# Line passes: one increment a step instead of two, and a filler matmul of 384 columns instead of 448

## The chip, the cores and the metric
The kernel runs on one Trainium2 chip, on 8 cores. Each core works on 4 of the 32 images, and the cores do not talk to each other while they compute. The time is the device time of the slowest core in microseconds (us). On each core TensorE (PE; its weight loads are PEld), VectorE (DVE), ScalarE (ACT), GpSimd (POOL) and SyncE (SP, which here issues DMAs) run their own instruction streams and wait for each other through semaphores.

## The reference
The input x has 32 images of 32 channels of 56 by 56. Four blocks are added to it, each on a normalised x:

```
x = x + _L0_conv_ref(_gn(x), ...)   # 3x3 convolution, rank 4 mix
x = x + _L1_conv_ref(_gn(x), ...)   # two Mamba scans over 56*56 tokens
x = x + _L2_conv_ref(_gn(x), ...)   # 5x5 depthwise convolution
x = x + _L3_conv_ref(_gn(x), ...)   # four line passes
```

Only the last block is touched. It walks over the lines of the image, down, up, right and left. Each new line needs the finished one before it:

```
def _scan_fwd(slices, w, b):
    def step(carry, s):
        new = s + jax.nn.relu(conv1d(carry, w, b))
        return (new, new)
```

`conv1d` is a 9-tap convolution along the line that mixes all 32 channels. The pass back (`_scan_bwd`) keeps the first and the last line and makes the ones between. The passes have 55, 54, 55 and 54 steps, 218 in all, and none of them can start before the one ahead of it is done.

## The kernel before
The stages ahead (the first convolution, the two scans, the depthwise convolution and the normalisations) fill the span up to about 918 us. `part_spatial` holds the rest.

A line is laid out as 128 partitions (32 channels times `Q` = 4 places within a block) by 56 columns (`STEP`: 14 blocks `QB` of the line times 4 images `B`). `ROWS_T` holds all lines for the passes down and up, `COLS_T` the same data turned for the passes right and left. `PASSES` lists buffer, first line, direction and steps of the four passes, `BASE[p]` the steps ahead of pass p, and n counts the steps through all four.

The kernel writes the step as a maximum. With s the old line and c the convolution without bias, s + relu(c + b) = max(s, s + b + c). For step n:

- ScalarE has made `BIASED` = s + b some time before (`add_bias`, L1913), and signals `s_pre`.
- TensorE has put this slice into PSUM bank `CV[n % 2]` with a matmul against the identity `eye`, for each half of the output partitions (`put_slice`, L1825). This is done one step ahead, behind the band matmuls of step n - 1.
- TensorE waits for `s_line` (line n - 1 ready) and adds the convolution: three bands (the own block, the one before and the one after) times two halves of 64 output partitions, L1864. These are six matmuls in the source. In float32 each becomes two instructions, so the trace has twelve a step.
- VectorE waits for `s_cv`, takes the maximum of the bank and the old line, writes the line in place and signals `s_line` (L2014).
- Behind the bands of step n TensorE issues the slice of step n + 1 and then a filler: `keep_warm`, L1813, a bfloat16 matmul of zeros into a bank that nobody reads. The order in its queue is: bands, slice, filler, bands, slice, filler.

The two halves of a band lie in different columns of TensorE's array; a half's last band is the one with `band == 1`.

After the second pass the image is turned (`ROWS_T` to `COLS_T`) in four groups of blocks, `TURN_GROUPS`, each as soon as its lines are ready: ScalarE copies 16 pieces a group (L1928), and of the last group half; VectorE copies the other half (L2019). After the fourth pass the same is done to make `OUT` (ScalarE L1940, VectorE L2023), GpSimd adds `X3BC` for the first three groups (L1806) and VectorE for the last (L2027), and one DMA stores the result. The third group of each, (2, 6), needs 47 of the pass's 54 lines. Between passes two and three TensorE issues 12 fillers of 512 columns.

Of the kernel before, what the change touches and what calls it, by code (L numbers as in the profile page):

```python
# [30 lines left out]
P = 128  # L31
# [1638 lines left out]
HALF_M = P // 2  # L1670

TURN_GROUPS = ((10, 14), (6, 10), (2, 6), (0, 2))

WARM_WIDTHS = (448,)
WARM_X3 = 24
WARM_ROWS = 12

# [3 lines left out]
def part_spatial(nc, I, X2, R, bank, fixed, projection, depthwise, out):  # L1681
# [6 lines left out]
    with ExitStack() as ctx:  # L1688
# [44 lines left out]
        s_cv = M.sem("line_conv_done")  # L1733
# [17 lines left out]
        def quarter(k):  # L1751
            return slice(C * k, C * (k + 1))
# [8 lines left out]
        def turn_piece(i, j, group):  # L1761
            lo, hi = group
            src = ROWS_T[quarter(j), :].rearrange("p (hb i wb b) -> p i hb wb b", i=Q, wb=QB, b=B)[:, i, lo:hi]
            to = COLS_T[quarter(i), :].rearrange("p (wb j hb b) -> p j hb wb b", j=Q, hb=QB, b=B)[:, j, lo:hi]
            return to, src
# [14 lines left out]
        with nc.Block() as block:  # L1780
            @block.sync
            def _(sp):
                for t, name in later_loads:
                    sp.dma_start(t[:, :], I[name]).then_inc(s_ld, 16)
                sp.wait_ge(s_zero, 1)
                for p in range(4):
                    for j in range(Q):
                        sp.dma_start(wr[quarter(j), p, j * C:(j + KR) * C], I["wr"][p]).then_inc(s_ld, 16)

                sp.wait_ge(s_sum, len(TURN_GROUPS))  # L1790
                sp.dma_start(outg, OUT[:, :]).then_inc(s_st, 16)
                sp.wait_ge(s_st, 16)
# [15 lines left out]
            @block.tensor  # L1808
            def _(pe):
                def keep_warm(n, width=512):  # L1810

                    for _ in range(n):
                        nc.tensor.matmul(IDLE[:, 0:width], warm[:, 0:P], warm[:, 0:width], start=True, stop=True)  # L1813

                def put_slice(p, k):

                    if p == 2 and k == 1:
                        keep_warm(12)
                        pe.wait_ge(s_turn, len(PIECES) * (len(TURN_GROUPS) - 1) + HALF_PIECES)
                        pe.wait_ge(s_turn2, HALF_PIECES)  # L1820
                    at = (PASSES[p][1] + k * PASSES[p][2]) * STEP
                    n = BASE[p] + k
                    pe.wait_ge(s_pre, n)
                    for m0 in range(0, P, HALF_M):
                        nc.tensor.matmul(CV[n % 2][m0:m0 + HALF_M, 0:STEP], eye[:, m0:m0 + HALF_M],  # L1825
                                         BIASED[:, p % 2, at:at + STEP], start=True, stop=False)

                def average(n, step):

                    if step == 0:  # L1830
                        pe.wait_ge(s_aggr, B * (n + 1))
                    else:
                        pe.wait_ge(s_step, 3 * (n + 1))
                    for j in range(Q):
                        nc.tensor.matmul(VA[quarter(j), B * step:B * (step + 1)], eyeq[:, :],  # L1835
                                         var[:, n, :] if step else mv[:, n, :, 0], start=True, stop=True).then_inc(s_avg, 1)

                average(0, 0)
                depthwise.tensor_rows(pe, D_REST[0], 1, 4)
                average(0, 1)  # L1840
                depthwise.tensor_rows(pe, D_REST[0], 2, 4)
                depthwise.tensor_rows(pe, D_REST[0], 3, 4)
                depthwise.tensor_rows(pe, D_REST[1], 0, 1)

                pe.wait_ge(s_zero, 2)
                keep_warm(WARM_X3)
                average(1, 0)
                average(1, 1)
                keep_warm(WARM_ROWS)

                pe.wait_ge(s_ld, 16 * n_later)
                pe.wait_ge(s_rows, B)
                put_slice(0, 1)
                for p, (buf, first, way, steps) in enumerate(PASSES):
                    for k in range(1, steps + 1):
                        n = BASE[p] + k
                        if n > 1:
                            pe.wait_ge(s_line, n - 1)
                        at = (first + (k - 1) * way) * STEP
                        for band, lo, hi in ((0, 0, QB), (-1, 1, QB), (1, 0, QB - 1)):  # L1860

                            for m0 in range(0, P, HALF_M):
                                w = wr[:, p, (Q - Q * band) * C + m0:(Q - Q * band) * C + m0 + HALF_M]
                                ins = nc.tensor.matmul(CV[n % 2][m0:m0 + HALF_M, lo * B:hi * B], w,  # L1864
                                                       buf[:, at + (lo + band) * B:at + (hi + band) * B],
                                                       start=False, stop=(band == 1))
                                if band == 1:
                                    ins.then_inc(s_cv, 1)
                        if k < steps:
                            put_slice(p, k + 1)  # L1870
                        elif p < 3:
                            put_slice(p + 1, 1)
                        for width in WARM_WIDTHS:
                            keep_warm(1, width)
# [68 lines left out]
            def _(v):  # L1943
# [63 lines left out]
                for p, (buf, first, way, steps) in enumerate(PASSES):  # L2007
                    for k in range(1, steps + 1):
                        at = (first + k * way) * STEP
                        row = buf[:, at:at + STEP]  # L2010
                        n = BASE[p] + k
                        v.wait_ge(s_cv, P // HALF_M * n)

                        nc.vector.tensor_tensor(row, CV[n % 2][:, 0:STEP], row, ALU.max).then_inc(s_line, 1)  # L2014
                    if p == 1:
                        v.wait_ge(s_line, BASE[2])
                        for i, j in PIECES[:HALF_PIECES]:
                            to, src = turn_piece(i, j, TURN_GROUPS[-1])
                            nc.vector.tensor_copy(to, src).then_inc(s_turn2, 1)  # L2019
# [143 lines left out]
```

## Time and profile before

| | |
|---|---|
| time, median of 3 | 1134.59 us |
| the three times | 1134.0, 1134.59, 1149.69 us |
| the profiled execution | 1134.63 us, span of its slowest core 1132.8 us |
| spans of the 8 cores | 1124.9 to 1132.8 us |
| line passes on that core | first band matmul 918.6 us, last maximum 1119.1 us |
| busy of the span | PE 76%, DVE 71%, ACT 68%, POOL 65% |

The shares of busy time are means over very different stages. In the scans DVE, POOL and ACT are all near full; in the line passes PE alone is, and the DMA engines are idle. The change lies in the line passes only, so its worth is read there: which of the engines' chains ends last in a step.

### The profile page before, as it was taken

To read this page: it belongs to the slowest core of one execution; us is meant where nothing else is said; L and a number is where in the kernel's file an instruction comes from. 1 tells how busy PE (TensorE), PEld (TensorE's weight loads), DVE (VectorE), ACT (ScalarE), POOL (GpSimd) and SP (SyncE) were. 2 spreads that over 40 slices of the span, in tenths; PEclk is the share of its full clock that TensorE was granted. 3 is DMA by queue.
4 is the path that set the end of the run, shared out by engine and by line. 5 is a ranking of instruction groups with operands and counts; after the bars stand their busy time and mean duration, and the time that the engine had idled before them with its cause. 6 is when DMAs were issued, how large, how long until landed. Compare 5 with 4: busy or idle time off the path is not lost. (4 is left out here: it accounts for less than half of the span.)

```text
span 1132.8 us, 19333 instructions; the slowest of 8 cores (1124.9 to 1132.8 us)
## 1 busy us (share of the span) xinstructions
PE 863.1 (76%) x6733; PEld 357.3 (32%) x6733; DVE 802.1 (71%) x914; ACT 772.0 (68%) x1766; POOL 732.4 (65%) x494
## 2 busy tenths in 40 slices
PE   0999757767768777877766877777677879999995
PEld 0444211211122122212211222122122347766773
DVE  4254159899998999899899999999987642222222
ACT  1156668778887887787788778877853278654275
POOL 5100149999999999999999999999997200000001
PEclk9999757767778787888988888796777989999998
DMA  6700178877887777786788777877671100000001
GB/s 151 162 20 1 35 173 179 182 166 173 178 182 168 173 175 172 169 179 157 176 181 180 163 173 173 179 170 171 153 184 27 24 1 2 3 2 2 3 2 58
DMA packets 45364, 136.60 MB, mean 121 GB/s; under 512 B 12792, under 2 KB 18802, under 8 KB 45010
## 3 DMA queue, kind: packets, MB, share of 16 engines
q1 hardware_dynamic: 45266, 135.36, 53.1%
q8 instruction: 53, 0.87, 0.3%
q14 instruction: 45, 0.37, 0.1%
HBM read 107.81 MB, written 16.11 MB: 109 GB/s over the span
## 5 line engine op out<-in xcount | busy, mean ns | idle before, releaser
L1181 DVE TENSOR_TENSOR_SCAN a_arena<-k_pair,a_arena 128x898 f32<-128x898 f32 x224 | 449.0, 2018 | 28.4 <-ACT k_pair L1058 18.0
L713 POOL TENSOR_TENSOR a_arena<-a_arena 128x896 f32<-128x896 f32 x223 | 428.2, 1932 | 15.2 <-PE k_bank L875 10.5
L1058 ACT ACTIVATE k_pair<-a_arena,a_a_neg 128x448 f32<-128x448 f32 x448 | 265.1, 625 | 9.4 <-DVE a_arena L1181 9.1
L861 PE MATMUL k_bank<-a_B,a_sel 96*128 96x448 bf16 x224 | 100.5, 449 | 151.6 <-ACT a_BS L1030 88.4
L1167 DVE TENSOR_TENSOR a_arena<-k_bank,a_arena 128x896 f32<-128x896 f32 x140 | 150.6, 1076 | 16.9 <-PE k_bank L861 14.8
L1250 POOL TENSOR_TENSOR a_arena<-a_BS,a_arena 128x896 f32<-128x896 f32 x84 | 149.1, 1775 | 0.9 <-DMA a_arena<-dd_scratch 0.9
L1806 POOL TENSOR_TENSOR d_OUT<-d_OUT,d_X3BC 128x896 f32<-128x896 f32 x3 | 6.3, 2086 | 220.9 <-ACT d_OUT L1940 220.9
L875 PE MATMUL k_bank<-a_arena,k_ksel 128*32 128x448 f32 x896 | 130.5, 664 | 18.1 <-POOL a_arena L713 15.6
L861 PEld LDWEIGHTS k_bank<-a_B,a_sel 96*128 96x128 bf16 x224 | 23.9, 107 | 288.0 <-ACT a_BS L1030 154.2
L247 PE MATMUL k_bank<-a_arena 96*128 96x448 f32 x168 | 68.9, 566 | 31.5 <-DMA a_arena<-a_arena 30.7
L1813 PE MATMUL k_bank<-d_warm 128*128 128x448 bf16 (+1 forms) x266 | 92.3, 376 | 0.0
L1487 PE MATMUL k_bank<-k_X,k_w_d 64*64 64x208 f32 (+7 forms) x414 | 85.0, 382 | 0.0
L312 ACT ACTIVATE k_X<-a_XH 32x112 f32<-32x112 f32 x112 | 45.3, 404 | 51.7 <-DVE a_XH L357 49.2
L2014 DVE TENSOR_TENSOR d_ROWS_T<-k_pair,d_ROWS_T 128x56 f32<-128x56 f32 x109 | 23.6, 217 | 77.3 <-PE k_pair L1864 77.3
L2014 DVE TENSOR_TENSOR d_COLS_T<-k_pair,d_COLS_T 128x56 f32<-128x56 f32 x109 | 23.6, 217 | 76.8 <-PE k_pair L1864 76.8
L1825 PE MATMUL k_pair<-d_BIASED,d_eye 128*64 128x56 f32 x872 | 63.4, 224 | 0.9 <-ACT d_BIASED L1913 0.9
L1864 PE MATMUL k_pair<-d_COLS_T,d_wr 128*64 128x52 f32 (+1 forms) x1308 | 60.9, 228 | 0.0
L1864 PE MATMUL k_pair<-d_ROWS_T,d_wr 128*64 128x52 f32 (+1 forms) x1308 | 60.9, 228 | 0.0
L811 PE MATMUL k_bank<-a_arena,a_w_dtp 128*128 128x448 f32 x56 | 50.7, 1009 | 6.3 <-DVE a_arena L1135 6.3
L352 DVE TENSOR_TENSOR a_arena<-k_bank,a_arena 128x448 f32<-128x448 f32 x28 | 17.3, 624 | 53.5 <-PE k_bank L247 53.5
L1864 PEld LDWEIGHTS k_pair<-d_COLS_T,d_wr 128*64 128x64 f32 x1308 | 46.9, 137 | 21.8 <-DVE d_COLS_T L2014 21.6
L1864 PEld LDWEIGHTS k_pair<-d_ROWS_T,d_wr 128*64 128x64 f32 x1308 | 46.9, 137 | 21.7 <-DVE d_ROWS_T L2014 21.7
(196 smaller groups left out, 1452.5 us busy)
## 6 DMA issues: line engine op xcount, KB each, us to landing
a_arena<-c_scratch SPq DMA_DIRECT2D x224, 224.0 KB, 5.6
a_arena<-dd_scratch SPq DMA_DIRECT2D x108, 448.0 KB, 7.6
dd_scratch<-a_arena SPq DMA_DIRECT2D x28, 448.0 KB, 2.5
a_arena<-a_XH SPq DMA_DIRECT2D x112, 56.0 KB, 6.5
a_arena<-a_arena SPq DMA_DIRECT2D x12, 232.0 KB, 5.4
a_arena<-a_arena SPq DMA_DIRECT2D x12, 174.0 KB, 4.0
a_arena<-dd_scratch SPq DMA_DIRECT2D x8, 224.0 KB, 7.2
a_arena<-cw_scratch SPq DMA_DIRECT2D x4, 392.0 KB, 8.4
```

What stands on the lines that cost most here:

```text
L247: ins = nc.tensor.matmul(CV[u % 3][:, 0:CHW], wconv[:, kw, :], stv[:, i, c * ROWS:(c + 1) * ROWS, kw:kw + W], start=(kw == 0), stop=(kw == 2))
L713: eng.tensor_tensor(HC[:, gu % 4, :, :], CS[:, g % C_SLOTS, gu % HALF_UNITS, :].unsqueeze(1).to_broadcast([P, DG, T]), HS[:, gu % UNITS_M, ...
L861: nc.tensor.matmul(BK[:, 0:T], sel[:, u, :], B3[:, k % 2, :], start=True, stop=True).then_inc(s_bsp, 1)
L875: ins = nc.tensor.matmul(Y[C * q:C * (q + 1), 0:T], ssum[:, :], HC[:, gu % 4, q % DG, :], start=False, stop=(pair % NG == NG - 1))
L1058: ins = nc.scalar.activation(decays(gu, dg), DDB[:, k % 2, br * DG + dg, 0, :], ACT.Exp, scale=a_neg[:, a:a + 1])
L1167: nc.vector.tensor_tensor(DB[:, gu % DB_SLOTS, :, 1:], BK[:, 0:T].unsqueeze(1).to_broadcast([P, DG, T]), DDB[:, k % 2, br * DG:(br + 1) * ...
L1181: nc.vector.tensor_tensor_scan(h, pairs[gu % 2][:, DA_AT:DA_AT + DG * T1], b, 0.0, ALU.mult, ALU.add).then_inc(s_scan, 1)
L1250: nc.gpsimd.tensor_tensor(DB[:, gu % DB_SLOTS, :, 1:], row.unsqueeze(1).to_broadcast([P, DG, T]), DDB[:, k % 2, br * DG:(br + 1) * DG, 1, ...
L1487: ins = nc.tensor.matmul(to[:, :, w0 * B:w1 * B], w_d[src, t, dst], rhs[:, :, (w0 + band) * B:(w1 + band) * B], start=(n == 0), stop=(n == ...
L1813: nc.tensor.matmul(IDLE[:, 0:width], warm[:, 0:P], warm[:, 0:width], start=True, stop=True)
L1825: nc.tensor.matmul(CV[n % 2][m0:m0 + HALF_M, 0:STEP], eye[:, m0:m0 + HALF_M], BIASED[:, p % 2, at:at + STEP], start=True, stop=False)
L1864: ins = nc.tensor.matmul(CV[n % 2][m0:m0 + HALF_M, lo * B:hi * B], w, buf[:, at + (lo + band) * B:at + (hi + band) * B], start=False, stop ...
```

## The change
The band matmuls signal VectorE once a step and not once for each of the two halves, and VectorE counts accordingly. The filler at the end of each step has 384 columns instead of 448. The fillers of 512 columns ahead of the passes and between the second and third stay.

```
-WARM_WIDTHS = (448,)
+WARM_WIDTHS = (384,)
...
                                 ins = nc.tensor.matmul(CV[n % 2][m0:m0 + HALF_M, lo * B:hi * B], w,
                                                        buf[:, at + (lo + band) * B:at + (hi + band) * B],
                                                        start=False, stop=(band == 1))
-                                if band == 1:
-                                    ins.then_inc(s_cv, 1)
+                        ins.then_inc(s_cv, 1)
...
-                        v.wait_ge(s_cv, P // HALF_M * n)
+                        v.wait_ge(s_cv, n)
```

No instruction changes its place. TensorE's queue in the fourth pass, before: bands from `wr` and `COLS_T`, slice from `BIASED` and `eye`, filler from `warm`; two rows of one line differ in their waits.

```order
 L1864 MATMUL k_pair<-d_COLS_T,d_wr 64x52 x4
 L1825 MATMUL k_pair<-d_BIASED,d_eye 64x56 [waits d_bias_added]
 L1825 MATMUL k_pair<-d_BIASED,d_eye 64x56
 L1813 MATMUL k_bank<-d_warm 128x448
 L1864 MATMUL k_pair<-d_COLS_T,d_wr 64x56 [waits d_line_ready]
```

The same place after:

```order
 L1864 MATMUL k_pair<-d_COLS_T,d_wr 64x52 x4
 L1825 MATMUL k_pair<-d_BIASED,d_eye 64x56 [waits d_bias_added]
 L1825 MATMUL k_pair<-d_BIASED,d_eye 64x56
 L1813 MATMUL k_bank<-d_warm 128x384
 L1864 MATMUL k_pair<-d_COLS_T,d_wr 64x56 [waits d_line_ready]
```

Only the filler's width differs; VectorE's queue is the same but for the number that it waits for.

## Rows read from the trace of the kernel before

**Rows 1.** The page: busy tenths in 40 slices, and the chain by engine and line.

```profile
PE   0999757767768777877766877777677879999995
...
DVE  4254159899998999899899999999987642222222
...
PEclk9999757767778787888988888796777989999998
DMA  6700178877887777786788777877671100000001
...
PE 17%; DVE 2%; ACT 2%; issue 0%; ACTq 0%; DVEq 0%
PE k_pair L1864 9%; PE k_bank L1813 6%; PE k_pair L1825 2%; ACT d_OUT L1940 1%; DVE d_X L1971 1%; ACT d_COLS_T L1928 1%; DVE d_bst L1976 1%; DVE d_X L1967 0%; PE k_bank L1487 0%; DVE d_mv L1948 0%; PE k_pair L1835 0%; DVE d_OUT L2027 0%; ACTq L1780 0%; ACT d_BIASED L1913 0%; ACT d_lvar L1880 0%
```

**Rows 2.** Windows: start, end, length, busy us by engine (instructions), clock, DMA.

```profile
core 7: us, PE busy (x) PEld busy (x) DVE busy (x) ACT busy (x) POOL busy (x), PEclk, DMA share, GB/s
100.00:200.00 100.00, 69.22 (x232) 23.08 (x234) 52.40 (x55) 71.07 (x155) 46.54 (x34) 0.72 0.49 113
421.00:440.00 19.00, 15.07 (x93) 5.43 (x93) 17.42 (x13) 14.71 (x34) 17.86 (x14) 1.00 0.80 171
...
920.00:940.00 20.00, 20.00 (x381) 14.19 (x377) 4.76 (x22) 19.88 (x53) 0.00 (x0) 1.00 0.01 2
```

**Rows 3.** Order of time, one ordinary step of the first pass.

```profile
start us, us, engine line op out<-in xcount [idle before <-releaser]
...
935.76 0.56 PE L1864 MATMUL k_pair<-d_ROWS_T,d_wr 128*64 128x56 f32 x12
...
936.09 0.23 PE L1864 MATMUL k_pair<-d_ROWS_T,d_wr 128*64 128x52 f32 x2
936.15 0.29 PE L1825 MATMUL k_pair<-d_BIASED,d_eye 128*64 128x56 f32 x4
...
936.37 0.36 PE L1813 MATMUL k_bank<-d_warm 128*128 128x448 bf16 x1
936.39 0.22 DVE L2014 TENSOR_TENSOR d_ROWS_T<-k_pair,d_ROWS_T 128x56 f32<-128x56 f32 x1 [0.69 <-PE k_pair L1864]
936.66 0.14 PEld L1864 LDWEIGHTS k_pair<-d_ROWS_T,d_wr 128*64 128x64 f32 x2 [0.20 <-DVE d_ROWS_T L2014]
```

**Rows 4.** Order of time, the start of the third pass.

```profile
1020.36 0.33 PE L1825 MATMUL k_pair<-d_BIASED,d_eye 128*64 128x56 f32 x4 [0.92 <-ACT d_BIASED L1913]
...
1020.62 0.36 PE L1813 MATMUL k_bank<-d_warm 128*128 128x448 bf16 x1
1020.91 0.20 PEld L1864 LDWEIGHTS k_pair<-d_COLS_T,d_wr 128*64 128x64 f32 x4 [0.20 <-issue]
```

**Rows 5.** Order of time, the last step of the first pass.

```profile
967.38 0.56 PE L1864 MATMUL k_pair<-d_ROWS_T,d_wr 128*64 128x56 f32 x12
...
967.76 0.31 PE L1825 MATMUL k_pair<-d_BIASED,d_eye 128*64 128x56 f32 x4
...
968.01 0.22 DVE L2014 TENSOR_TENSOR d_ROWS_T<-k_pair,d_ROWS_T 128x56 f32<-128x56 f32 x1 [0.69 <-PE k_pair L1864]
968.01 0.36 PE L1813 MATMUL k_bank<-d_warm 128*128 128x448 bf16 x1
968.30 0.20 PEld L1864 LDWEIGHTS k_pair<-d_ROWS_T,d_wr 128*64 128x64 f32 x4 [0.20 <-DVE d_ROWS_T L2014]
```

**Rows 6.** Order of time in the scans: a matmul that signals VectorE alone.

```profile
523.67 0.58 PE L861 MATMUL k_bank<-a_B,a_sel 96*128 96x448 bf16 x1
...
524.29 1.09 DVE L1167 TENSOR_TENSOR a_arena<-k_bank,a_arena 128x896 f32<-128x896 f32 x1 [0.35 <-PE k_bank L861]
```

**Rows 7.** Groups by form, 1016.2 to 1020.3 us; then the same fillers in order of time.

```profile
L1813 PE MATMUL k_bank<-d_warm 128*128 128x512 bf16 x12 | 2.8, 380 | 0.0
...
1016.67 2.76 PE L1813 MATMUL k_bank<-d_warm 128*128 128x512 bf16 x12
```

**Rows 8.** Order of time, the end of the second pass.

```profile
1010.74 9.10 ACT L1928 ACTIVATE d_COLS_T<-d_ROWS_T 32x224 f32<-32x224 f32 x24 [7.89 <-DVE d_ROWS_T L2014]
...
1016.82 0.22 DVE L2014 TENSOR_TENSOR d_ROWS_T<-k_pair,d_ROWS_T 128x56 f32<-128x56 f32 x1 [0.69 <-PE k_pair L1864]
```

**Rows 9.** Order of time, the end of the fourth pass.

```profile
1112.81 0.22 DVE L2014 TENSOR_TENSOR d_COLS_T<-k_pair,d_COLS_T 128x56 f32<-128x56 f32 x1 [0.69 <-PE k_pair L1864]
...
1119.13 0.22 DVE L2014 TENSOR_TENSOR d_COLS_T<-k_pair,d_COLS_T 128x56 f32<-128x56 f32 x1 [0.69 <-PE k_pair L1864]
...
1113.06 13.42 ACT L1940 ACTIVATE d_OUT<-d_COLS_T 32x224 f32<-32x224 f32 x24 [4.32 <-DVE d_COLS_T L2014]
```

**Rows 10.** Waits before L1864 in 918:1010 and 1020.5:1112.7, then before all of L2014.

```profile
  DVE d_ROWS_T L2014: 20.3, 101
...
  DVE d_COLS_T L2014: 20.2, 101
  issue: 0.2, 1
...
  PE k_pair L1864: 154.0, 218
```

## The prediction
> **What bounds the kernel now.** I read the slices of the page first. The line passes are the last fifth of the span; from the 34th to the 39th PE is at 9, DVE at 2, the DMA engines at 0 and the granted clock at 9 tenths [rows 1]. The windows are sharper: in 920 to 940 us PE is busy for all 20.00 us at clock 1.00 and DVE for 4.76 us [rows 2]. A busy PE is no proof that PE is the bound, since its matmul ends are modelled and one of its lines is a filler. So next comes the chain that ended last. It gives 17% of the span to PE and 2% each to DVE and ACT; L1864 (the band matmuls) has 9%, L1813 (the filler) 6%, L1825 (the next step's bias slice) 2% [rows 1]. Already here the filler stands on the chain, between two steps.
>
> One step, read from the order of time [rows 3]: the band matmuls start at 935.76, the slice of the next line at 936.15, the filler at 936.37, VectorE's maximum at 936.39 for 0.22 us, the next bands at 936.66. The period is 0.90 us, and over the seven steps from 1112.81 to 1119.13 it is 6.32 / 7 = 0.903 us [rows 9]. Two chains go round in that time, and each has to be costed:
>
> VectorE's chain: bands, the increments, maximum, increment, bands. The maximum ends at 936.39 + 0.22 = 936.61 and the bands start 0.05 us later. TensorE's own chain: bands, slice, filler, bands, with 936.66 - 936.37 = 0.29 us from the start of the filler to the next bands.
>
> Which ends last? The trace answers in two places. At 1020.62 us the filler runs when the line that the next bands need has been ready for over three microseconds (the maximum of 1016.82, [rows 8]), and still the bands start at 1020.91, again 0.29 us after it; the profile puts that wait to "issue", to nothing that it shows [rows 4]. So 0.29 us after a 448-column filler is the earliest that bands can start. At the turn into the second pass the slice takes a little longer (0.31 us for its four matmuls, not 0.29), and its filler starts at 968.01, 0.63 after the bands at 967.38 and not 0.61, while the maximum starts in its usual place, 0.63 after the bands. It ends at 968.23, and the next bands start at 968.30, 0.07 us behind it and 0.29 behind the filler [rows 5]. VectorE was early by some 0.02 us and it gained nothing: the filler sets the start. In the ordinary step the two chains agree to about 0.01 us, so both have to become shorter for the step to become shorter.
>
> **Part one, the increments.** Before, the last matmul of each half signals; after, only the very last does. VectorE needs the last anyway, so on paper no waiting goes. But the row shows a cost: the last pair ends at 936.09 + 0.23 = 936.32 and the maximum starts at 936.39, 0.07 us later [rows 3]. Where one matmul signals alone, at 523.67 + 0.58 = 524.25, VectorE starts at 524.29, 0.04 us later [rows 6]. The difference, 0.03 us (0.02 to 0.05 with the rounding of four numbers), I take as the price of the second of two increments that fall due together. VectorE's chain falls from 0.903 to about 0.87 us (0.853 to 0.883). PE issues the same matmuls, and the wait for s_cv only changes its number, so nothing is queued anew.
>
> The Trainium skill, "TensorE: Matmul & The Clock Gate", section "The cost: per-tile semaphore tail", says that increments of concurrent tiles are written one after the other, at 26.3 ns each, and that one on the last matmul is enough because matmuls complete in order. By that figure VectorE's chain would fall to 0.877 us, level with the filler's chain below, and the sum would be 5.4 us in place of 5.5.
>
> **Part two, the filler.** 64 columns fewer. Twelve fillers of 512 columns one behind the other take 2.76 us, of which the last's own 0.38 us is no spacing: 2.38 / 11 = 0.216 us each, 0.42 ns a column at the full clock [rows 7]. So 64 columns are 0.027 us, and TensorE's chain falls from 0.903 to 0.876 us. The other pieces of this chain (0.39 us bands, 0.22 us slice) issue at the engine's own pace and do not change. The row's lower bound on this term is zero (if what follows the filler were a fixed wait for the engine to drain from its start); against it stands that the slice, whose matmuls have 56 columns, is followed by the filler after 0.22 us from its first of four, and the 448-column filler holds the next load for 0.29 us, so the hold grows with the columns.
>
> **Sum for a step.** The later of 0.876 and 0.87: the filler's chain, by a hair. A step saves 0.027 us. If the increment is worth only 0.02, VectorE's chain at 0.883 is later and a step saves 0.020.
>
> **How many steps count.** Not all 218. At 1010.74 ScalarE starts copying what line 47 of the second pass released, after 7.89 us idle, and works until the third pass can start at 1020.36; the last seven steps lie beside that [rows 4, 8]. At the end it is the same: ScalarE starts at 1113.06 after 4.32 us idle and has 13.42 us of copies, while the last maximum was at 1119.13 [rows 9]. A faster step there makes line 54 ready earlier, and nobody waits for it. So the path holds the gaps between steps up to these two points: 101 waits of the bands for VectorE in 918 to 1010 us, and 101 and one "issue" in 1020.5 to 1112.7 us [rows 10]. The latter too has a filler ahead of it. That is 203 times 0.027 = 5.5 us. The two maxima that release ScalarE come 0.03 us early on top: 0.06 us. ScalarE's earlier copies have slack: it was idle for 7.89 and 4.32 us when those last groups came, and 16 lines less 0.43 us leave it nearly all of that. Its bias lines are far ahead too, but for the first of passes two and four, whose lateness of 0.02 us [rows 5] stays as it is. Sum: 5.5 us.
>
> The profiled execution took 1134.63 us beside a span of 1132.8 us, and the median shown is 1134.59, so the two scales agree. 1134.6 - 5.5 = **1129.1 us**, half a per cent faster. A measurement of this kernel tells about 2% from no change, so this counts as within 2%.
>
> **Rivals.**
> 1. VectorE's chain is the only bound and the filler not. Then all of the increment counts: 203 times 0.03 to 0.036 is 6.1 to 7.3 us, 1127.3 to 1128.5 us. For it: the bands always start about 0.05 us behind the maximum's end. Against it: the 0.29 us without any wait for VectorE [rows 4], and the 0.07 us at the pass boundary [rows 5].
> 2. The change doesn't do what it says: the time between matmul end and VectorE's start is no cost of two increments but of this place (a column half, a PSUM bank), and stays 0.07 us. Then VectorE's chain stays at 0.903 and the shorter filler only waits: 0 to 2 us, 1132.6 to 1134.6 us. For it: [rows 6] is another matmul form, 96 rows on 128 columns. Against: that is the only ground.
> 3. The clock falls. The filler is there to keep TensorE at work, and a step's filler share goes from 187 ns of 903 (448 columns at 0.42 ns) to 160 of 876. If that were too little, the line passes would run like the stretch of 100 to 200 us, whose granted clock was 0.72, between the levels of 1.2 and 2.4 GHz [rows 2]. TensorE's chain, 0.876 us all at its own pace, would be 0.876 / 0.72 = 1.22 us, and 203 steps would cost 203 times 0.31 = 64 us: 1199 us, slower than before. It becomes a loss as soon as the mean clock of the line passes falls under 0.876 / 0.903 = 0.97. Against it: in 421 to 440 us the clock stood at 1.00 with PE busy for 15.07 of 19.00 us, well under the line passes' share, and this change takes 3 points of a step's 100 from the filler and shortens the step too [rows 2].
>
> **Chances.** My forecast, a step shorter by 0.020 to 0.027 us, 1129 to 1131: 0.74. Rival 1: 0.08. Rival 2: 0.12. Rival 3: 0.03. The remaining 0.03 are for something that I don't see in the stages ahead of the line passes, which the change doesn't touch. The range is 1126.0 to 1133.5 us: it takes in the forecast, rival 1, the upper half of rival 2's gains, and about a microsecond of spread below (two of the three times shown lie 0.6 us apart). Faster by over 2% needs 23 us, over 0.11 us for each of 203 steps, more than both edits together hold: 0.01. Within 2%: 0.95. Slower by over 2%: 0.04, rival 3 and its milder forms.
>
> **What would show it.** Each step on its own: period 0.876 us between maxima; the filler of 384 columns starts 0.61 us after the bands as before, and the bands 0.265 us after it and not 0.29; the maximum starts 0.04 us after the last band matmul's end, 0.59 to 0.60 after the bands' start; from the end of the maximum to the bands 0.05 to 0.06 us, a shade more than before, since the filler and not VectorE is the later one. VectorE's idle time ahead of L2014 falls from 154.0 us for 218 [rows 10] to about 148 us. ScalarE's idle ahead of the last copies shrinks by about 0.4 us. Clock 1.00 in each window from 920 us on. A period of 0.867 with the bands exactly 0.05 behind the maximum would be rival 1; a maximum still 0.07 us behind the matmuls rival 2; a window under 1.00 rival 3. I would be wrong at the root if the filler's hold of 0.29 us were not to scale with its columns.

## The result

The changed kernel took 1130.73 us, median of 21 runs, against 1135.63 us for the kernel before, also 21 runs. The ratio is 0.9958 with a 95% interval of 0.9943 to 0.9974: 0.4% faster, or about 4.8 us (3.0 to 6.5). The forecast was 5.5 us less and 1129.1 us. Beside one experiment it was timed again: 0.9965 (0.9942 to 0.9989). The medians of both kernels hold a few executions in which a whole die ran at a lower clock; the ratios leave those out.

In the page of the changed kernel the filler's share of the chain that ended last has gone from 6% to 5% [rows 1]:

```profile
PEclk9989858867878778787898887787867889999998
...
PE k_pair L1864 9%; PE k_bank L1813 5%; PE k_pair L1825 2%; ACT d_OUT L1939 1%; DVE d_X L1970 1%; ACT d_COLS_T L1927 1%; DVE d_bst L1975 1%; DVE d_X L1966 0%; ACT d_ROWS_T L1902 0%; PE k_bank L1487 0%; DVE d_mv L1947 0%; PE k_pair L1835 0%; ACT d_BIASED L1912 0%; DVE d_OUT L2026 0%; ACT d_lvar L1879 0%
```

The same step as in [rows 3], in order of time. Line numbers from L1867 on are one lower than before, since the diff takes a line out.

```profile
935.07 0.56 PE L1864 MATMUL k_pair<-d_ROWS_T,d_wr 128*64 128x56 f32 x12
...
935.46 0.29 PE L1825 MATMUL k_pair<-d_BIASED,d_eye 128*64 128x56 f32 x4
935.67 0.22 DVE L2013 TENSOR_TENSOR d_ROWS_T<-k_pair,d_ROWS_T 128x56 f32<-128x56 f32 x1 [0.66 <-PE k_pair L1864]
...
935.68 0.34 PE L1813 MATMUL k_bank<-d_warm 128*128 128x384 bf16 x1
935.94 0.43 PEld L1864 LDWEIGHTS k_pair<-d_ROWS_T,d_wr 128*64 128x64 f32 x12 [0.17 <-DVE d_ROWS_T L2013]
935.94 0.56 PE L1864 MATMUL k_pair<-d_ROWS_T,d_wr 128*64 128x56 f32 x12
...
936.55 0.22 DVE L2013 TENSOR_TENSOR d_ROWS_T<-k_pair,d_ROWS_T 128x56 f32<-128x56 f32 x1 [0.66 <-PE k_pair L1864]
```

From maximum to maximum it is 0.88 us, VectorE's idle time ahead of each 0.66 in place of 0.69. The maximum now starts ahead of the filler (0.60 after the bands) and not behind it (0.63). From the filler to the next bands it is 935.94 - 935.68 = 0.26 us; that was 0.29. From the end of the maximum, 935.89, to the bands it is still 0.05 us.

The third pass starts as in [rows 4], with a wait for nothing that the profile shows, 0.26 us behind the filler:

```profile
1018.36 0.33 PE L1825 MATMUL k_pair<-d_BIASED,d_eye 128*64 128x56 f32 x4 [1.07 <-ACT d_BIASED L1912]
...
1018.62 0.34 PE L1813 MATMUL k_bank<-d_warm 128*128 128x384 bf16 x1
...
1018.88 0.43 PEld L1864 LDWEIGHTS k_pair<-d_COLS_T,d_wr 128*64 128x64 f32 x12 [0.17 <-issue]
```

The two places where steps stop to count, in answer to [rows 8] and [rows 9]: ScalarE's idle time in brackets ahead of the third group of copies was 7.89 and 4.32 us. Behind them VectorE's waits, for [rows 10]: before the bands, up to the turn and from the third pass on, then the sum ahead of all 218 maxima.

```profile
1008.75 1.62 ACT L1927 ACTIVATE d_COLS_T<-d_ROWS_T 32x224 f32<-32x224 f32 x4 [7.48 <-DVE d_ROWS_T L2013]
...
1108.12 0.22 DVE L2013 TENSOR_TENSOR d_COLS_T<-k_pair,d_COLS_T 128x56 f32<-128x56 f32 x1 [0.66 <-PE k_pair L1864]
1108.37 13.40 ACT L1939 ACTIVATE d_OUT<-d_COLS_T 32x224 f32<-32x224 f32 x24 [3.89 <-DVE d_COLS_T L2013]
...
1114.26 0.21 DVE L2013 TENSOR_TENSOR d_COLS_T<-k_pair,d_COLS_T 128x56 f32<-128x56 f32 x1 [0.66 <-PE k_pair L1864]
...
  DVE d_ROWS_T L2013: 17.6, 101
...
  DVE d_COLS_T L2013: 17.5, 101
  issue: 0.2, 1
...
  PE k_pair L1864: 148.5, 218
```

TensorE's granted clock was full in a stretch of the first pass and through most of the last two. Windows of the same core: start, end, length, busy us by engine (instructions), clock, DMA.

```profile
920.00:940.00 20.00, 20.00 (x391) 14.68 (x390) 4.86 (x23) 19.90 (x55) 0.00 (x0) 1.00 0.01 3
1022.00:1100.00 78.00, 78.00 (x1517) 57.12 (x1514) 19.25 (x89) 36.66 (x117) 2.09 (x1) 1.00 0.01 3
```

The seven steps from 1108.12 to 1114.26 take 6.14 / 7 = 0.877 us each. ScalarE's copies still take 13.4 us and still end the kernel, so those seven steps are 0.18 us shorter and nothing on the path gains by it. From the first band matmul to the end of the span it was 1132.8 - 918.6 = 214.2 us and is 1128.4 - 919.2 = 209.2 us: 5.0 us went out of the part that was forecast to lose 5.5. The rest, up to 918 us, is the same code and scatters by more than that: the cores' spans are 1124.9 to 1132.8 us before and 1120.6 to 1128.4 us after.

### The profile page after: what moved, and what is told of

It reads as the page before. It is cut to its first block and busy times, and to the rows that moved or that the text cites. A ratio compares the mean times of both kernels' runs of the same rounds, so it can differ in the third digit from the quotient of the medians.

```text
span 1128.4 us, 19326 instructions; the slowest of 8 cores (1120.6 to 1128.4 us)
## 1 busy us (share of the span) xinstructions
PE 858.9 (76%) x6726; PEld 358.7 (32%) x6733; DVE 797.3 (71%) x914; ACT 772.5 (68%) x1766; POOL 733.1 (65%) x494
## 5 line engine op out<-in xcount | busy, mean ns | idle before, releaser
L875 PE MATMUL k_bank<-a_arena,k_ksel 128*32 128x448 f32 x896 | 133.9, 680 | 9.0 <-POOL a_arena L713 6.3
L1487 PE MATMUL k_bank<-k_X,k_w_d 64*64 64x208 f32 (+7 forms) x414 | 90.4, 401 | 0.0
L1813 PE MATMUL k_bank<-d_warm 128*128 128x384 bf16 (+1 forms) x263 | 85.5, 352 | 0.3 <-issue 0.2
L1864 PE MATMUL k_pair<-d_COLS_T,d_wr 128*64 128x52 f32 (+1 forms) x1308 | 60.9, 228 | 0.0
L1864 PE MATMUL k_pair<-d_ROWS_T,d_wr 128*64 128x52 f32 (+1 forms) x1308 | 60.9, 228 | 0.0
L1487 PEld LDWEIGHTS k_bank<-k_X,k_w_d 64*64 64x64 f32 (+1 forms) x414 | 39.3, 161 | 54.6 <-issue 53.6
L247 PEld LDWEIGHTS k_bank<-a_arena 96*128 96x128 f32 x168 | 33.3, 203 | 66.4 <-issue 61.0
```

Source lines behind the costliest of these rows:

```text
L247: ins = nc.tensor.matmul(CV[u % 3][:, 0:CHW], wconv[:, kw, :], stv[:, i, c * ROWS:(c + 1) * ROWS, kw:kw + W], start=(kw == 0), stop=(kw == 2))
L875: ins = nc.tensor.matmul(Y[C * q:C * (q + 1), 0:T], ssum[:, :], HC[:, gu % 4, q % DG, :], start=False, stop=(pair % NG == NG - 1))
L1487: ins = nc.tensor.matmul(to[:, :, w0 * B:w1 * B], w_d[src, t, dst], rhs[:, :, (w0 + band) * B:(w1 + band) * B], start=(n == 0), stop=(n == ...
```

## The experiments

**Each half of the change alone.** The theory on record was two chains of the same length; then either edit by itself must do nothing. One increment with the old filler:

```
-WARM_WIDTHS = (384,)
+WARM_WIDTHS = (448,)      # of the changed kernel
```

> One increment a step, filler still 448 columns. Two-chain theory (TensorE's own chain with the filler and VectorE's chain both took 0.903 us before): the filler still holds the bands for 0.29 us, so the period stays at 0.903 us; the maximum starts 0.05 us after the last band matmul and not 0.07, and the gap between the end of the maximum and the bands grows from 0.05 to about 0.08 us. Time as before, ratio 0.999 to 1.001. Rival, VectorE's chain alone is the bound: period 0.877 us, time as the changed kernel, ratio 0.995.

Measured: 1136.83 us, ratio 0.9993 (0.9965 to 1.0021); VectorE idle for 154.0 us ahead of its 218 maxima, as before. One step in order of time:

```profile
940.45 0.22 DVE L2013 TENSOR_TENSOR d_ROWS_T<-k_pair,d_ROWS_T 128x56 f32<-128x56 f32 x1 [0.69 <-PE k_pair L1864]
...
940.46 0.36 PE L1813 MATMUL k_bank<-d_warm 128*128 128x448 bf16 x1
940.75 0.43 PEld L1864 LDWEIGHTS k_pair<-d_ROWS_T,d_wr 128*64 128x64 f32 x12 [0.20 <-DVE d_ROWS_T L2013]
...
941.35 0.22 DVE L2013 TENSOR_TENSOR d_ROWS_T<-k_pair,d_ROWS_T 128x56 f32<-128x56 f32 x1 [0.69 <-PE k_pair L1864]
```

VectorE is done at 940.67 and the bands start at 940.75, 0.08 us later, where it had been 0.05. They start 0.29 behind the filler. The 0.03 us that VectorE gained it now waits. Rival 1 of the prediction is out. The profile still puts the wait down to VectorE: of two releasers it can name only the one with a semaphore.

The other half, the filler of 384 columns with both increments:

```
-WARM_WIDTHS = (448,)
+WARM_WIDTHS = (384,)      # of the kernel before
```

> Two increments a step, filler of 384 columns. Two-chain theory: VectorE's chain still takes 0.903 us (the maximum 0.07 us after the last band matmul, bands 0.05 us after the maximum), the bands now start 0.29 us after the filler although it would release them after 0.265. Time as before, ratio 0.999 to 1.001. Rival, the filler alone is the bound: period 0.877 us, ratio 0.995.

Measured: 1136.64 us, ratio 0.9991 (0.9964 to 1.0018).

```profile
940.03 0.34 PE L1813 MATMUL k_bank<-d_warm 128*128 128x384 bf16 x1
940.05 0.22 DVE L2014 TENSOR_TENSOR d_ROWS_T<-k_pair,d_ROWS_T 128x56 f32<-128x56 f32 x1 [0.69 <-PE k_pair L1864]
940.32 0.43 PEld L1864 LDWEIGHTS k_pair<-d_ROWS_T,d_wr 128*64 128x64 f32 x12 [0.20 <-DVE d_ROWS_T L2014]
...
940.95 0.22 DVE L2014 TENSOR_TENSOR d_ROWS_T<-k_pair,d_ROWS_T 128x56 f32<-128x56 f32 x1 [0.69 <-PE k_pair L1864]
```

The filler would release the bands after 0.26 us, but they start 0.29 behind it, 0.05 behind VectorE: its chain alone is 0.90 us. Summed over the 218 maxima VectorE's idle time is 153.7 us. The intervals of the two times reach about 3 us to each side and could hide part of the gain; the idle times, 154.0 and 153.7 us beside 154.0 before and 148.5 after, leave no room for it. So each edit is worth nothing by itself, and the two together 4.8 us.

**The filler's hold by its columns.** In the changed kernel:

```
-WARM_WIDTHS = (384,)
+WARM_WIDTHS = (512,)
```

> One increment, filler of 512 columns. If the filler's hold on the next bands is its columns at 0.42 ns plus a fixed part, it is 0.265 + 128 x 0.42 ns = 0.318 us after the filler's start, and the period 0.61 + 0.318 = 0.930 us, with the bands 0.10 us behind the maximum's end. Rival, a hold that does not grow above 448 columns: 0.903 us.

Measured, one execution: 1141.66 us, VectorE idle 159.6 us ahead of its maxima.

```profile
940.46 0.39 PE L1813 MATMUL k_bank<-d_warm 128*128 128x512 bf16 x1
940.78 0.43 PEld L1864 LDWEIGHTS k_pair<-d_ROWS_T,d_wr 128*64 128x64 f32 x12 [0.23 <-DVE d_ROWS_T L2013]
...
941.38 0.22 DVE L2013 TENSOR_TENSOR d_ROWS_T<-k_pair,d_ROWS_T 128x56 f32<-128x56 f32 x1 [0.71 <-PE k_pair L1864]
```

The hold is 0.32 us, with 448 columns 0.29, with 384 0.26: it grows by about 0.03 us for 64 columns. The 108 steps from the first maximum of the first pass to the last of the second are finer: 94.7, 97.5 and 100.4 us with 384, 448 and 512 columns, so 0.026 and 0.027 us a step for 64 columns, as the prediction took it.

**Below 384 columns.** The same line with (256,), and with no filler in the steps at all, ():

> One increment, filler of 256 columns. Two-chain theory: VectorE's chain now sets the step. From the changed kernel's rows it is 0.877 us or within a few ns below, since there too the bands came 0.05 us behind the maximum, so the period stays at 0.87 to 0.877 us and the time at that of the changed kernel, ratio to before 0.995. Rival, the filler alone is the bound and the maximum has slack: period 0.877 - 128 x 0.42 ns = 0.823 us, ratio 0.985. Clock rival: a window of the line passes under 1.00 and a ratio over 1.

> One increment, no filler in the steps. If the clock stays at 1.00: period 0.87 to 0.877 us as with 256 columns, ratio 0.995. Clock rival of the prediction: with TensorE issuing for some 0.55 of 0.877 us in a step the granted clock falls in the line passes, the period becomes 1.1 to 1.4 us where it is low, and the ratio 1.02 to 1.06.

Measured with 256 columns: 1130.34 us, ratio 0.9945 (0.9912 to 0.9978), VectorE idle 148.4 us. Without a filler: ratio 0.994 (0.9894 to 0.9987), VectorE idle 148.0 us, and the bands 0.05 us behind the maximum. The changed kernel has 148.5. The step without a filler:

```profile
940.17 0.22 DVE L2013 TENSOR_TENSOR d_ROWS_T<-k_pair,d_ROWS_T 128x56 f32<-128x56 f32 x1 [0.66 <-PE k_pair L1864]
940.44 0.43 PEld L1864 LDWEIGHTS k_pair<-d_ROWS_T,d_wr 128*64 128x64 f32 x12 [0.33 <-DVE d_ROWS_T L2013]
...
941.05 0.22 DVE L2013 TENSOR_TENSOR d_ROWS_T<-k_pair,d_ROWS_T 128x56 f32<-128x56 f32 x1 [0.66 <-PE k_pair L1864]
```

So VectorE's chain by itself is 0.877 us, and 384 columns make TensorE's chain the same to less than 0.003 us. A narrower filler has nothing to give. Both widths ran once more, side by side on one chip:

> One increment, filler of 256 columns, beside the changed kernel with 384. Theory that below 384 the filler buys nothing since VectorE's chain sets the step, and that it costs only where the clock falls: same fast executions within 0.3% as 384 columns, period 0.877 us; 0 to 1 of 48 core executions alone at a low clock. Rival, the danger seen with 128 columns reaches up to 256: 3 or more of 48, median 3 us or more above that with 384.

> The changed kernel itself, on the same chip as the next one. Ratio to before 0.9943 to 0.9974, period 0.877 us, no core alone at a low clock in the line passes.

Measured: ratios 0.9952 (0.9934 to 0.997) with 256 columns and 0.9965 (0.9942 to 0.9989) with 384, medians 1130.58 and 1130.37 us.

**What the filler is for.** The version without it had a median of 1144.33 us, though two of its four executions are as quick as any: in the other two, one or two cores stood at a mean clock of 0.80 with 1156 to 1159 us while the other cores of their die had 0.85 and 1121 to 1129. It ran again:

> The kernel without fillers in the steps once more, for the clocks by core. In its first four executions three of 32 cores had a mean clock of 0.80 with a span of 1156 to 1159 us while their neighbours stood at 0.85 and 1120 to 1129 us. Theory, without the filler a core can stay at or fall to the low clock in the line passes by itself: some cores again at 0.80 and 30 us longer, alone on their die, 2 to 8 of 48. Rival, that was the disturbance that also the kernel before shows, of a whole die: no core alone.

Six executions: 1128.37, 1133.77, 1162.32, 1158.31, 1155.5 and 1159.95 us. In each of the last four one or two cores were at 0.79 to 0.80 and 1154 to 1161 us, the others of the same die at 0.84 to 0.86 and under 1130. That is 8 of 80 core executions in all (the expectation below has 7, a miscount). Both kept traces of this version are of executions without such a core, with a clock of 1.00 on every core from 920 to 1085 us, so where in the passes those eight lost the clock is not shown. Then a narrow filler, (128,):

> One increment, filler of 128 columns. VectorE's chain sets the step as with 256 columns and without a filler: period 0.877 us, fast executions 0.994 to 0.995 of before. What is open is the clock by core: without a filler 7 of 80 core executions stood at 0.79 to 0.80 by themselves and took some 30 us more, with 256 columns or more none. Theory, it depends on how much the filler adds: with 128 columns fewer than 7 in 80, 0 to 3 of 48. Rival, a filler of this size doesn't keep the clock: 4 or more of 48, median above 1150 us.

Median 1137.11 us of 12 runs, ratio 0.9999 (0.9967 to 1.003): what the change had won is gone. Three of 96 core executions were 14.6 to 18.5 us above all others of their die, one of them in the profiled execution; five more stood 5 to 9 us above. Spans and clocks by core:

```profile
core 4: 1121.6 us, clock 0.854
core 5: 1145.9 us, clock 0.820
core 6: 1121.4 us, clock 0.856
```

Core 5 by windows (start, end, length, busy by engine, granted clock, DMA), and steps of it in order of time:

```profile
960.00:980.00 20.00, 19.18 (x391) 14.71 (x390) 4.86 (x23) 15.75 (x62) 0.00 (x0) 1.00 0.01 3
...
1014.00:1017.00 3.00, 2.41 (x45) 1.92 (x47) 0.43 (x2) 2.98 (x13) 0.00 (x0) 0.93 0.02 5
1017.00:1021.00 4.00, 4.00 (x61) 3.34 (x59) 0.65 (x3) 4.00 (x18) 0.00 (x0) 0.50 0.00 0
1021.00:1085.00 64.00, 64.00 (x869) 52.75 (x865) 11.06 (x51) 8.84 (x39) 0.00 (x0) 0.50 0.01 2
...
1089.00:1115.00 26.00, 24.90 (x508) 18.97 (x504) 6.51 (x30) 18.42 (x47) 2.09 (x1) 1.00 0.01 3
```

```profile
1016.42 0.22 DVE L2013 TENSOR_TENSOR d_COLS_T<-k_pair,d_COLS_T 128x56 f32<-128x56 f32 x1 [0.66 <-PE k_pair L1864]
...
1018.89 0.22 DVE L2013 TENSOR_TENSOR d_COLS_T<-k_pair,d_COLS_T 128x56 f32<-128x56 f32 x1 [1.04 <-PE k_pair L1864]
...
1020.15 0.22 DVE L2013 TENSOR_TENSOR d_COLS_T<-k_pair,d_COLS_T 128x56 f32<-128x56 f32 x1 [1.04 <-PE k_pair L1864]
```

The clock falls to 0.50, 1.2 GHz, just behind the turn, where TensorE had waited for ScalarE's copies, and it stays there for some 70 us although the bands run on without a break. A step takes 1.26 us at that clock instead of 0.877. The first two passes, at 1.00 from the start, never lost it on this core. Core 4 of the same execution also lost it just behind its turn, but had it back after a few steps:

```profile
1014.00:1016.00 2.00, 2.00 (x30) 1.66 (x32) 0.23 (x2) 2.00 (x10) 0.00 (x0) 0.50 0.00 0
...
1018.00:1020.00 2.00, 1.93 (x41) 1.40 (x37) 0.60 (x3) 2.00 (x10) 0.00 (x0) 1.00 0.03 8
```

The other six cores kept it. So with this filler the steps keep a clock that they have, and once it is lost they may win it back at once or not for most of a pass; what decides between the two no run shows. With 256 columns (10 executions) and 384 (33 executions) no core stood more than 9.1 us above the next one of its die, and in every kept trace of these widths the clock was 1.00 on all eight cores from the turn to 1085 us. In two of the 33 executions, however, two cores of one die were 8 and 9 us above its other two; the kernel before has such pairs as well. Between 128 and 256 nothing was tried.

**What an increment costs.** Four increments a step, from the last two bands of each half, VectorE waiting for four:

```
-                        ins.then_inc(s_cv, 1)
+                                if band:
+                                    ins.then_inc(s_cv, 1)
...
-                        v.wait_ge(s_cv, n)
+                        v.wait_ge(s_cv, 4 * n)
```

> Four increments a step: the last two bands signal for each half, and VectorE waits for four a step; filler 384. Theory that increments cost only where they fall due together, 0.026 us for each that queues behind another: the first two fall due 0.058 us earlier and are done by then, so VectorE's chain is that of two increments and the period 0.903 us, with the maximum 0.07 us after the last band matmul. Rival, each increment costs 0.026 us wherever it stands: maximum 0.12 us after, period 0.955 us.

Measured, one execution: 1135.39 us, VectorE idle 153.7 us, just as with two increments and the same filler.

```profile
941.03 0.34 PE L1813 MATMUL k_bank<-d_warm 128*128 128x384 bf16 x1
941.05 0.22 DVE L2014 TENSOR_TENSOR d_ROWS_T<-k_pair,d_ROWS_T 128x56 f32<-128x56 f32 x1 [0.69 <-PE k_pair L1864]
941.32 0.43 PEld L1864 LDWEIGHTS k_pair<-d_ROWS_T,d_wr 128*64 128x64 f32 x12 [0.20 <-DVE d_ROWS_T L2014]
```

The two that fall due a band earlier cost nothing (a band is two pairs of matmuls here, 0.12 us, and not the 0.058 us of the expectation). What costs is the second of the two that fall due together at the end. Its size, from VectorE's idle time in two kernels where its chain alone sets the step: (153.7 - 148.4) / 218 = 0.024 us.

**A try at a faster step.** Each band in four quarters instead of two halves:

```
-HALF_M = P // 2
+HALF_M = P // 4
...
-WARM_WIDTHS = (384,)
+WARM_WIDTHS = (256,)
```

> Each band in four quarters of 32 output partitions and not in two halves (slice too), one increment, filler of 256 columns so that it is not the bound. Twelve matmul instructions of the bands become 24, the same arithmetic. If the pace of the bands (0.058 us for a pair) is the 64-column weight load, a load of 32 columns lets it fall towards the stream of 112 columns, 0.047 us, and the period falls by up to 0.05 us to 0.83 to 0.86 us, ratio 0.985 to 0.992. Rival, the issue of the instructions is the bound (0.0065 us for each, 16 for a band pass): period 0.88 to 1.1 us, ratio 0.996 to 1.04.

Measured: 1144.08 us, ratio 1.0071 (1.0056 to 1.0085), slower. Yet an undisturbed step is quicker, 0.83 us. In order of time, and then, of the same core, what the bands' weight loads waited for over all passes (us in total, times, longest):

```profile
940.42 0.22 DVE L2013 TENSOR_TENSOR d_ROWS_T<-k_pair,d_ROWS_T 128x56 f32<-128x56 f32 x1 [0.61 <-PE k_pair L1864]
...
940.69 0.39 PE L1864 MATMUL k_pair<-d_ROWS_T,d_wr 128*32 128x56 f32 x15
941.60 0.18 PEld L1864 LDWEIGHTS k_pair<-d_ROWS_T,d_wr 128*32 128x32 f32 x9 [0.66 <-issue]
...
PEld k_pair L1864 <- issue: 11.5, 24, 0.7
```

VectorE idles 0.61 us before its maximum, so 0.61 + 0.22 = 0.83 us. But within the bands the weight loads stand still for 0.66 us, and wait for nothing the profile shows. They do so 24 times, 11.5 us, on this line alone, where the changed kernel has one such wait of 0.2 us. In all, VectorE idles 161.9 us ahead of its maxima, 13.5 more than with two halves and the same filler, and the medians are 13.7 us apart: the standstills eat the shorter step and more. To see whether the small filler is at fault, (448,) with quarters:

> Bands in quarters with a filler of 448 columns. In the version with 256 columns an undisturbed step took 0.828 us with 0.31 us from filler to bands, and every few steps TensorE stood 0.4 to 0.8 us for nothing that the profile shows. The 448-column filler holds the bands for 0.29 us, so an undisturbed step stays at 0.828 us. Theory, the standstills come from the number of instructions that have to be brought to TensorE's queue: they stay, span 8 us or so above before. Rival, they come from the small filler or the clock: gone, period 0.828 us throughout and the time 203 x 0.075 = 15 us below before.

Measured, one execution: 1143.84 us, the standstills still there.

```profile
PEld k_pair L1864 <- issue: 15.0, 36, 0.7
```

It is not the filler, and the granted clock was 1.00 in the passes of both kernels. That the instructions don't arrive in time fits: there are 26309 in place of 19326 by the pages, and the DMA engines move 5 GB/s in 940 to 1000 us where they moved 3 in the kernel before. The traces say more. Call it a standstill where two starts of TensorE, matmuls and weight loads counted together, lie more than 0.42 us apart. Leaving out the turn there are 35 in the passes of the first kernel's slowest core and 34 in the second's. From each to the next it is 256 instructions or a whole multiple of 256, without exception, whichever line the standstill falls on. So they go by the count of instructions, not by what the instructions do or wait for. That is how it would look if TensorE's instructions arrived in blocks of 256 and a block was sometimes late; why one is late no run shows.

## Why the prediction was right, point by point

- **Both chains bound the step.** Shown by the two halves of the change, 0.9993 and 0.9991 by themselves. The row that told it blind was the bands' start 0.29 us behind a filler with nothing left to wait for [rows 4].
- **One reading on the way was loose.** The line that the third pass starts from was not ready with the maximum of 1016.82 [rows 8]. What the bands read is its turned copy, and ScalarE's copies ended at 1010.74 + 9.10 = 1019.84. TensorE waits for them ahead of the slice at 1020.36, so at 1020.62 there was still nothing left to wait for, and the conclusion stands.
- **The filler: 0.027 us for 64 columns.** Shown: 0.26, 0.29 and 0.32 us of hold for 384, 448 and 512 columns, and 0.026 and 0.027 us a step between them.
- **The increment: here the step was mis-sized.** The prediction took 0.03 us, from a matmul in the scans that signals alone and is followed 0.04 us later [rows 6], and put VectorE's chain at about 0.87, the filler's later "by a hair". It measured 0.024 to 0.026 us: without a filler the step is still 0.877 us. So the chains tie after the change as before, and the 6.1 to 7.3 us of rival 1 were never to be had. The comparison went across two forms of matmul; with one increment the gap here is 0.05 us (the bands end at 935.94 + 0.56 = 936.50, the maximum starts at 936.55), not the 0.04 us there. The sum of the prediction hardly hung on it, because the two terms came out within 0.003 us of each other. That is luck as far as the rows go: an increment worth less would have taken from the gain. The Trainium skill's 26.3 ns an increment ("TensorE: Matmul & The Clock Gate", "The cost: per-tile semaphore tail") agrees with the trace for the two that fall due together, and so does the level finish that the prediction worked out from it; with four increments it would add 0.05 us, an estimate from its figure, and the trace shows none of that. That the first two were through before the last two fell due is the likely reason, and argued.
- **203 steps, not 218.** ScalarE's idle time ahead of its last groups shrank by 0.41 and 0.43 us, as forecast, and its copies still end both halves.
- **The sum.** 5.5 us forecast; 5.0 in the profiled execution from the first band on; 3.0 to 6.5 by the interval.
- **The clock.** Right that it would hold with 384 columns. The ground given was too weak: busy TensorE in the scans at 1.00 says what keeps a clock, not what wins it back, and core 5 with 128 columns shows the mechanism of rival 3 at full price behind the turn. That price was put at 1.22 us a step for a mean clock of 0.72; at 0.50 it was 1.26 us, with a smaller filler.

## What to carry to other kernels

When two chains through the same step end together, test each edit alone and both together before dropping either: here each was worth nothing, and the pair half a per cent. A filler that keeps the clock is on the path as soon as what it holds back is ready. Size it to end with the other chain and leave it there: a narrower one wins nothing, and with 128 columns and with none the clock was lost on some cores. Of increments on matmuls that end together, keep the last. Splitting matmuls into more instructions can cost more than the shorter chain gives.

## What the hardware showed unexpectedly

- Steps that never lost the full clock over two passes did not win it back for some 70 us once it had fallen at the turn, with a filler of 128 columns. Of the eight cores two lost it; the other was back at 1.00 within a few steps.
- Without a filler 8 of 80 core executions cost about 30 us more, the others nothing.
- Quarters of a band made the undisturbed step 0.05 us shorter and the kernel 0.7% slower, by standstills of TensorE of about half a microsecond, always 256 of its instructions apart or a multiple of that.
